# Attention scores on half the rows of TensorE, two heads in turn, in a fused decoder block

**Profiler page.** The page is one execution under the profiler, slowest core; times in us unless marked ns, Lnnn a source line. Parts: engine busy times, 40 slices in busy tenths (PEclk is TensorE's granted clock), DMA queues, the critical chain, the costliest instruction groups (busy, mean ns, idle before and its releaser), DMA issues.

```text
span 415.7 us, 10858 instructions
## 1 busy us (share of the span) xinstructions
PE 384.5 (92%) x3164; PEld 349.4 (84%) x3164; DVE 307.1 (74%) x1016; ACT 320.1 (77%) x1104; POOL 290.3 (70%) x318
## 2 busy tenths in 40 slices
PE   7789999999999999999999999979789999999880
PEld 6568998989889989799898998968789999999780
DVE  6776879889898888987889879795444252338776
ACT  5488889788788898888879888767788677778612
POOL 6876667767686776568878887784466778887730
PEclk9999999999999999999999999988999999999995
DMA  7999700000000000000000000016356775789331
GB/s 231 254 416 393 227 2 15 2 13 14 2 13 4 13 13 2 16 3 27 26 10 28 15 27 28 8 40 200 97 149 164 217 213 155 208 268 281 94 109 38
DMA packets 34153, 41.94 MB, mean 101 GB/s; under 512 B 4560, under 2 KB 22992, under 8 KB 34096
## 3 DMA queue, kind: packets, MB, share of 16 engines
q1 hardware_dynamic: 29952, 34.61, 27.5%
q0 software_dynamic: 2496, 5.25, 3.5%
q10 hardware_dynamic: 1648, 1.39, 1.1%
HBM read 25.89 MB, written 15.34 MB: 99 GB/s over the span
## 4 chain that ended last, share of the span: by engine, by line
PE 54%; DVE 14%; POOL 10%; ACT 9%; issue 8%; DMA 4%; SPq 1%; ACTq 0%; DVEq 0%; POOLq 0%
PE ps L1330 9%; PE ps L1394 6%; PE ps L1350 5%; PE ps L1338 5%; PE ps L1499 5%; PE ps L1406 5%; ACT probs L566 4%; PE ps L1304 4%; PE ps L1283 3%; PE ps L1285 3%; PE ps L1284 3%; POOL y_tokens L762 3%; DMA y_tokens<-y_out,y_to 2%; POOL rot L743 2%; DVE rope_sin L873 1%
## 5 line engine op out<-in xcount | busy, mean ns | idle before, releaser
L566 ACT ACTIVATE probs<-ps,negmax 128x128 f32<-128x128 f32 x256 | 90.7, 369 | 16.5 <-DVE negmax L878 15.8
L743 POOL TENSOR_TENSOR rot<-rope_cos,rope_sin 128x512 f32<-128x512 f32 x64 | 82.2, 1286 | 22.0 <-DVE rope_sin L873 21.5
L528 ACT ACTIVATE g_sb<-ps,vec_cols 128x128 f32<-128x128 f32 x184 | 57.5, 365 | 19.1 <-PE ps L1394 17.8
L1330 PE MATMUL ps<-kT,qT 128*128 128x128 f32 x512 | 69.4, 279 | 0.0
L747 POOL TENSOR_TENSOR probs<-probs,rden 128x512 f32<-128x512 f32 x64 | 66.6, 1041 | 3.0 <-DVE rden L883 2.8
L1330 PEld LDWEIGHTS ps<-kT,qT 128*128 128x128 f32 x512 | 64.5, 194 | 1.7
L762 POOL DMA_INDIRECT y_tokens<-y_out,y_to x46 | 45.7, 993 | 20.3 <-DVE y_out L1026 13.6
L1394 PE MATMUL ps<-xT,w_in 128*128 128x128 f32 x368 | 56.4, 276 | 2.3 <-ACT g_sb L528 2.3
L1406 PE MATMUL ps<-w_sb,g_sb 128*128 x368 | 56.6, 277 | 1.3 <-DVE y_out L1026 1.2
L573 ACT ACTIVATE probsT<-ps 128x512 f32<-128x512 f32 x64 | 38.7, 605 | 24.8 <-PE ps L1338 24.8
L566 ACT ACTIVATION_READ_ACCUMULATOR probs<-ps,negmax 128x1 f32 x256 | 53.0, 207 | 0.0
(11 more groups left out here) (149 smaller groups left out, 853.1 us busy)
## 6 DMA issues: line engine op xcount, KB each, us to landing
w_in<-in_L_ffn_w_dram SPq DMA_DIRECT2D x46, 256.0 KB
x_slots<-zeros SPq DMA_DIRECT2D x8, 680.0 KB, 10.1
x_slots<-zeros SPq DMA_DIRECT2D x8, 408.0 KB, 13.7
x_in<-x_slots SPq DMA_DIRECT2D x46, 68.0 KB, 3.4
w_sb<-in_L_attn_w_qkv_dram SPq DMA_DIRECT2D x6, 256.0 KB, 4.9
y_pair<-y_tokens ACTq DMA_DIRECT2D x5, 256.0 KB, 4.7
ctx_in<-in_ctx_dram SPq DMA_DIRECT2D x16, 64.0 KB, 1.8
ctxT_in<-in_ctx_t_dram SPq DMA_DIRECT2D x16, 64.0 KB, 2.1
```

Source lines behind the costliest of these rows:

```text
L528: ins = act.activation(g_sb[:, u % 2, f, :], h_ps[which][:, j * SLOTS:(j + 1) * SLOTS], ACT.Gelu, bias=vec_cols[:, bass.ds(e * FT + (2 + f ...
L566: e = act.activation(probs[:, t, h, :], score_ps[t % 2][:, h * N:(h + 1) * N], ACT.Exp, bias=negmax[:, t, h:h + 1], accum_out=den[:, t, h: ...
L743: pool.tensor_tensor(o, co, si[:, :, ::-1, :], ALU.add).then_inc(s_rot, 1)
L1330: ins = pe.matmul(score_ps[t % 2][:, j * N:(j + 1) * N], qT[:, r, side, pair, :], kT[:, r, pair, :], start=True, stop=True)
```

**Starting point.**

- median of 3 runs: 417.64 us (416.8 to 418.46)
- profiled execution, its own time: 417.5 us
- its span in the profile: 415.7 us
- TensorE matmuls busy: 384.5 us (92%)
- ScalarE busy: 320.1 us (77%)
- VectorE busy: 307.1 us (74%)
- GpSimd busy: 290.3 us (70%)
- score matmuls (L1330): 512 records, 69.4 us busy
- exponentials (L566): 256, 90.7 us busy

**Computes.**

```python
# self-attention, 16 heads of 64
qkv = layernorm(x) * gamma + beta  @ w_qkv
qr, kr = rotate(q), rotate(k)
scores = einsum('bhid,bhjd->bhij', qr, kr) * HD ** -0.5
out = einsum('bhij,bhjd->bhid', softmax(scores), v)
x = layernorm(x + out @ w_out + b_out)
# cross-attention with ctx, causal mask, one head
x = layernorm(x + softmax((x @ ctx.T + mask) / sqrt(128)) @ ctx)
# 8 experts, the best 2 of each token, then the experts' own normalisation
x = layernorm(x + layernorm(moe(x)) * ln_g + ln_b)
```

**Change tried.** A go of scores now makes eight heads. For each of four pairs, the head on rows 0 to 63 goes into one bank and the head on rows 64 to 127 into the other; each matmul contracts over 64 rows. There is one copy of the queries without zeros, and one instruction on ScalarE to make it. Each go waits for both banks, and stands behind the values of the batch before. The late normalisations leave the addition of epsilon to ScalarE, as the bias of its square root.

```diff
-        qT = sb("qT", [128, 2, 2, PAIRS, N])
+        qT = sb("qT", [128, 2, PAIRS, N])
...
                 dve.wait_ge(self.s_mv, self.tiles_done)
+                if made is not None or late:
+                    return
                 dve.tensor_scalar(self.veps[:, at:at + k], self.mv[:, at:at + k, 1], EPS, None,
                                   ALU.add).then_inc(self.s_veps, 1)
...
-                act.wait_ge(self.s_veps, n)
-                act.activation(self.veps[:, at:at + k], self.veps[:, at:at + k], ACT.Sqrt).then_inc(self.s_dev, 1)
+                act.wait_ge(self.s_mv, n * k)
+                act.activation(self.veps[:, at:at + k], self.mv[:, at:at + k, 1], ACT.Sqrt,
+                               bias=vec_cols[:, 2 + E * FT:3 + E * FT]).then_inc(self.s_dev, 1)
...
-                    act.activation(qT[0:HD, r, 0, four, :], turned[0:HD], ACT.Copy)
-                    act.activation(qT[HD:128, r, 1, four, :], turned[HD:128], ACT.Copy).then_inc(s_rotT_sb, 1)
+                    act.activation(qT[:, r, four, :], turned, ACT.Copy).then_inc(s_rotT_sb, 1)
...
-            pool.memset(qT[HD:128, 0, 0, :, :], 0.0).then_inc(s_blank[0], 1)
...
-                    pool.memset(qT[HD:128, 1, 0, :, :], 0.0).then_inc(s_blank[0], 1)
...
-            dve.memset(qT[0:HD, :, 1, :, :], 0.0).then_inc(s_blank[1], 1)
...
-            def scores(b, r, t):
-                pe.wait_ge(s_rotT_sb, 4 * b + (2 if t < 2 else 4))
-                after(pe, s_exp, 4 * b + t - 1)
-                if b == 0 and t == 0:
-                    pe.wait_ge(s_blank[0], 2)
-                    pe.wait_ge(s_blank[1], 1)
+            def scores(b, r, o):
+
+                pe.wait_ge(s_rotT_sb, 4 * b + 2 * o + 2)
+                after(pe, s_exp, 4 * b + 2 * o)
                 for j in range(4):
-                    pair, side = head_of(t, j)
-                    ins = pe.matmul(score_ps[t % 2][:, j * N:(j + 1) * N], qT[:, r, side, pair, :], kT[:, r, pair, :],
-                                    start=True, stop=True)
-                ins.then_inc(s_scores, 1)
+                    for side in range(2):
+                        pair, _ = head_of(2 * o + side, j)
+                        rows_of = slice(HD * side, HD * side + HD)
+                        ins = pe.matmul(score_ps[side][:, j * N:(j + 1) * N], qT[rows_of, r, pair, :], kT[rows_of, r, pair, :],
+                                        start=True, stop=True)
+                        if j == 3:
+                            ins.then_inc(s_scores, 1)
...
                 b = t.b
+                if t.has(-1):
+                    values(b - 1, t.ring(-1), 0)
                 if t.has(0):
                     scores(b, t.ring(0), 0)
                 if t.has(-1):
-                    values(b - 1, t.ring(-1), 0)
                     transpose_probs(b - 1, 2)
...
                 drain(b, 0)
-                if t.has(0):
-                    scores(b, t.ring(0), 1)
...
-                if t.has(0):
-                    scores(b, t.ring(0), 2)
                 if t.has(-1):
                     values(b - 1, t.ring(-1), 1)
+                if t.has(0):
+                    scores(b, t.ring(0), 1)
...
                 if t.has(0):
-                    scores(b, t.ring(0), 3)
                     transpose_probs(b, 1)
```

More of the change, by code:

```diff
@@ L141, in decoder_kernel @@
         ropes = sb("ropes", [128, 2, 2, HD])
-        vec_cols = sb("vec_cols", [128, 2 + E * FT])
+        vec_cols = sb("vec_cols", [128, 3 + E * FT])
         gamma, beta = vec_cols[:, 0:1], vec_cols[:, 1:2]
@@ L244, in __init__, with moments @@
                 self.tiles_done = 0
-            def moments(self, dve, tiles, at=0, made=None):
+            def moments(self, dve, tiles, at=0, made=None, late=False):
                 k = len(tiles)
@@ L306, in decoder_kernel @@
         s_ones = sem("ones_set")
-        s_blank = [sem("other_heads_blanked_by_GpSimd"), sem("other_heads_blanked_by_VectorE")]
         s_zeros = sem("zeros_set")
@@ L710, in _ @@
             pool.memset(zeros[:, :], 0.0).then_inc(s_zeros, 1)
-            pool.wait_ge(s_zeros, 1)
-            pool.memset(qT[HD:128, 0, 0, :, :], 0.0).then_inc(s_blank[0], 1)
-            pool.wait_ge(s_blank[0], 1)
             pool.wait_ge(s_half, 1)
@@ L803, in iteration @@
                     pool.wait_ge(s_xc, 1)
-                    pool.memset(qT[HD:128, 1, 0, :, :], 0.0).then_inc(s_blank[0], 1)
-                    pool.wait_ge(s_blank[0], 2)
                 if b == -2:
@@ L1194, in add_residual @@
                 dve.wait_ge(s_y3, k + 1)
-                norm_3.moments(dve, [z2[:, k % Z_RING, i, :] for i in range(WIDE)], at)
+                norm_3.moments(dve, [z2[:, k % Z_RING, i, :] for i in range(WIDE)], at, late=k >= FIRST_SETS)
             def last_norm(k):
@@ L1622 @@
     vecs = _np.concatenate([inputs["L0_attn_ln_gamma"][None, :], inputs["L0_attn_ln_beta"][None, :],
-                            inputs["L0_ffn_b1"].reshape(E * FT, 128)], 0)
+                            inputs["L0_ffn_b1"].reshape(E * FT, 128),
+                            _np.full((1, 128), EPS, _np.float32)], 0)
     given.append(("vecs", _np.ascontiguousarray(vecs.T)))
```

**Estimate beforehand.** The prediction took TensorE to bound the batch loop: 16.78 - 3.84 + 2.05 = 15.0 us a batch, about 15.6 us expected, 1.2 us saved 16 times (19 us), plus half a microsecond from memsets and epsilon; 398 us, range 391 to 409.

**Effect.** New time over old: 0.9926, so faster.

The changed kernel took 414.42 us (median of 14 runs, 412.63 to 416.83), the kernel before 417.25 us on the same chips (14 runs). The ratio is 0.9926, 95% interval 0.9902 to 0.9951: faster by 0.7%, about 3 us, where 19 were forecast and 391 us to 409 us given as the range.

A forecast was written before the change was run, and what follows sets the result against it.

The forecast's parts named there:

- The overlap: Score matmuls in the batch loop: row halves overlap as column halves do, so 3.84 us a batch becomes about 2.05 us.
- What a batch gives back: Batch loop: with VectorE and ScalarE this full, a batch falls from 16.78 to about 15.6 us, 1.2 us saved, 16 times.
- the second go: Scores: its wait for the second group of exponentials, about 4.8 us, is nearly hidden behind some 5.4 us of TensorE work.
- TensorE bounded the kernel before: Batch loop: TensorE sets the pace, busy 148.15 of 150 us between 100 and 250 us.
- VectorE's work: Batch loop: VectorE keeps its work, 14.5 us a batch, taken from 130.05 of 150 us busy.
- one query copy less on ScalarE: Batch loop: one of two query copies (0.59 us) goes, so ScalarE drops from 14.4 to 13.8 us a batch.
- its rival: Scores: halves don't overlap, tile-shape changes or paired banks cost; 16.8 us plus 0.2 us waits a batch, about 421 us; slower: 0.03.
- the epsilon on ScalarE: Late normalisations: saves some tenths of a microsecond at the end; with the memsets, half a microsecond together.
- The memsets at the start: Very start, before the queries are needed: 1.77 and 0.95 us long; with the epsilon, half a microsecond saved together.

**Why the prediction was wrong.**

**The overlap: right.** The prediction took it that two matmuls on different 64-row halves of TensorE run at the same time, as two on different column halves did. A go of 16 records takes 1.09 us; the scores of a batch went from 3.83 to 2.18 us, 1.65 us saved where 1.79 were forecast. The Trainium skill says the same (TensorEngine Tiling, sections Theoretical Speedup, up to twice, and Key Properties, tiles operate independently), and the trace agrees. With the eight matmuls of a go ordered so that neighbours share their rows, the go took 1.61 us and the kernel 428.8 us.

**What a batch gives back: wrong, and this is the step that failed.** The prediction compared sums of work (TensorE 15.0 us, VectorE 14.5, ScalarE 13.8), added some room because two engines were so full, and put the batch at 15.6 us: 1.2 us saved, 16 times. It followed no chain of waits through VectorE's order. The batch took 16.67 us for 16.78. Step by step on TensorE, start to next start, summed over one batch of each trace (us):

| | before | after | |
|---|---|---|---|
| scores | 3.83 | 2.18 | -1.65 |
| values, with the waits behind them | 2.05 | 3.07 | +1.02 |
| transposed rotations, and the wait for VectorE's rotation products | 1.50 | 1.91 | +0.41 |
| transposed probabilities | 1.82 | 1.98 | +0.16 |
| last matmul of each projection, with its wait | 1.60 | 1.39 | -0.21 |
| all else | 5.98 | 6.14 | +0.16 |
| batch | 16.78 | 16.67 | -0.11 |

The main cause of the measured outcome is in these rows: TensorE saved 1.65 us a batch and spends 1.54 of them again, about 1.0 us of it idle (1.05 us a batch against 0.04 before). The largest piece, 0.87 us from start to start with 0.80 us of it idle, is the first go waiting for the last exponentials of the batch before.

So the steady batches gave little of the 3 us. Measured where the projection out of the heads starts, the changed kernel was 0.3 us ahead in the first batch and 1.1 us in the ninth, then 3.8 us in the thirteenth (246.16 and 242.36 us), and 2.5 us in the last. Most of the gain lies in batches in which ScalarE, not VectorE, copies the values' results out of PSUM and VectorE has sums to make for the router; which of its waits went away there was not traced.

**The first go was overlooked.** The prediction checked whether the second go would wait for its bank (4.8 us of other engines' work against 5.4 us of TensorE's) and found it nearly hidden. That was right: its step is 0.15 us longer. It never asked the same of the first go. Before, the first group of a batch needed only the bank of group three, so its scores ran beside the exponentials of group four and VectorE found them ready. In the timelines of the kernel before (TensorE, ScalarE, VectorE) the scores start at 130.54, the exponentials at 130.49, and the maxima at 132.93 with no wait:

```profile
130.54 1.14 PE L1330 MATMUL ps<-kT,qT 128*128 128x128 f32 x8
...
130.49 0.37 ACT L566 ACTIVATE probs<-ps,negmax 128x128 f32<-128x128 f32 x1 [0.73 <-DVE negmax L878]
...
132.93 0.67 DVE L878 TENSOR_REDUCE negmax<-ps 128x4 f32<-128x512 f32 x1
```

With both banks written in one go, these scores wait for group four's exponentials, these for group four's maxima, and the maxima stand in VectorE's order 6 us behind scores that are already there. With one line of the changed kernel moved, so that these maxima come directly behind those of group three, it took 411.94 us (ratio 0.9851) with no wait ahead of the first go.

**A sum of busy time isn't a bound that can be reached.** VectorE was busy 45.8 of 50 us in the steady part of the changed kernel. It works through one fixed order, and TensorE meets that order at every projection, maximum and head copy. When the early maxima removed one wait, half came back at the next hand-over (the batch took 16.28 us, not 15.6 to 16.0). With two copies of 0.68 us a batch moved from VectorE to ScalarE the batch took 16.24 us; with the four reductions shortened by 1.06 us in all it took 16.01 us and the kernel 408.88 us. The same shortening left the batch of the kernel before at 16.78 us. So the prediction was right that TensorE bounded the kernel before, and wrong on how near the next limit was: TensorE got out of the way by a tenth of a microsecond before VectorE's order and the paired banks held it. VectorE's work was also taken too low, 14.5 us a batch from a stretch that includes later batches, in which ScalarE makes the copies of the values; in the steady part it is 45.4 / 50.33 x 16.78 = 15.1 us. Some 2 us of that are no work: three operations of about 0.34 us take 3.1 us together because they stand still beside GpSimd (the rows are in the last section). A busy sum with stalls in it says neither how much an engine has to do nor how much room it has.

**The smaller pieces.** No run shows that one query copy less on ScalarE (19 us of its work in the whole kernel) bought any time. The kernel before with that copy gone and 64-row matmuls in the old order took 431.46 us. It shows a price that the prediction named in its rival and left out of its sum: going over to half the rows and back, about 0.2 us a time. In the changed kernel a go of 16 records takes 1.09 us where eight pairs at 0.112 us would take 0.90, twice a batch. The edge ahead of the values, which use half the columns, costs about the same (0.20 us for a step of 0.11), but the kernel before had that one too. The Trainium skill states that a change of tiling mode drains TensorE (TensorEngine Tiling, Key Properties); the longer steps at the edges fit that, though no run here shows a drain by itself.

By the last copy of the projected values 270.1 - 265.7 = 4.4 us were saved; about 2 us of it were lost before the first hidden layer of the experts. In the last batch the second go waits 1.22 us for exponentials and then runs at the lower of the two clocks (1.2 GHz), 2.08 us for all eight heads, while VectorE idles 2.01 us for the first four. The granted clock is 0.50 from 271.8 to 282.1 us in the changed kernel and from 276.7 to 283.5 us in the kernel before, so 3.4 us longer; in the 5 us ahead of its fall TensorE was busy 2.78 us, before 3.07 us:

```profile
276.92 2.08 PE L1325 MATMUL ps<-kT,qT 64*128 64x128 f32 x16 [1.22 <-ACT probs L568]
...
279.00 0.69 DVE L873 TENSOR_REDUCE negmax<-ps 128x4 f32<-128x512 f32 x1 [2.01 <-PE ps L1325]
```

From the first hidden layer of the experts to the end both kernels take 125.3 us (415.7 - 290.4 and 413.2 - 287.9), so the epsilon on ScalarE did nothing that can be seen. The memsets at the start are worth 0.2 us at most (first copy of the projected values at 16.9 and 16.7 us).

**What stays open.** How the lost 1.5 us divide between the paired banks and VectorE's order can't be told: all eight banks of PSUM have a use in the loop, and a second pair for the eight heads was not tried. Nor was the early maxima put together with the other edits, so how far the batch can fall towards 15 us is not shown.

**What to carry over.**

When one operation on the limiting engine gets cheaper, price the change by the next engine's order, not by its busy sum: for each instruction that the faster engine now reaches earlier, find what it waits for and where that stands in the other engine's list. Joining two double-buffered pieces of work into one halves the buffering; check the wait at both ends of the loop, the one that crosses from one turn to the next above all. A quick test for who holds a loop is to shorten one engine's instruction in both kernels: here the same cut gave a batch nothing before and 0.66 us after. It says whether an engine's instruction is on the way, and not yet which wait it is in.

**What the runs showed of the hardware.**

- Float32 matmuls of 128 columns taken in turn on rows 0 to 63 and 64 to 127, into two banks: in the changed kernel the two records of a pair start 0.036 us apart and the next pair comes 0.112 us after the pair before (median of 32 goes; the first pair of a go is 0.007 us apart). Records one behind another on the same half follow at 0.112 us each (the old order on half the rows), the same as on all 128 rows: half the rows save nothing without a partner.
- Groups on half the rows cost about 0.2 us more at their edges, each time, when full-array matmuls stand around them (four groups of the old order: 0.88 us).
- VectorE's small operation that makes `xc` took 1.20 us in the kernel before and the changed one, and 0.35 us with the early maxima. VectorE first, then GpSimd, in the changed kernel:

```profile
145.89 1.20 DVE L888 TENSOR_SCALAR xc<-x_all,norm_x_mv,norm_x_rstd 128x128 f32<-128x128 f32 x1
147.01 1.31 DVE L888 TENSOR_SCALAR x<-y,norm_mv,norm_rstd 128x128 f32<-128x128 f32 x1
...
145.97 1.04 POOL L745 TENSOR_TENSOR probs<-probs,rden 128x512 f32<-128x512 f32 x1
146.97 1.27 POOL L741 TENSOR_TENSOR rot<-rope_cos,rope_sin 128x512 f32<-128x512 f32 x1
```

  Both end 0.08 us after the GpSimd operation beside them (147.09 and 147.01, 148.32 and 148.24). So does every operation of this line that lasts over 0.4 us in the first 250 us of all eight traces, 26 to 35 in each: its end comes 0.080 to 0.092 us after an end on GpSimd. With the early maxima `xc` was done at 127.42 us, before that GpSimd operation began at 127.80. VectorE stood still until GpSimd had finished. The Trainium skill describes it (SBUF — State Buffer, Terms: the shared port pair is held for a whole instruction and the loser blocks); these rows agree. For `xc` VectorE's record even begins 0.08 us before GpSimd's, and VectorE was the one that waited. No run here sets the ports apart from another cause. So part of VectorE's busy time, 0.85 us a batch from this one operation and about 2.3 us from all three of its kind (1.20, 1.31 and 0.87 us for some 0.34 each, an estimate from these rows), is waiting that the profile counts as work.
